# Turning the second residual with early fp32 identity products and three bf16 factor diagonals

**Profiler page.** How to read it: one execution, slowest core, us unless ns; L and a number is a source line. 1 busy time by engine, 2 the same in 40 slices (tenths; PEclk the granted TensorE clock), 3 DMA queues, 4 the chain that set the end, 5 groups by cost and what they waited for, 6 DMA issues and landing times.

```text
span 68.5 us, 1315 instructions; the slowest of 8 cores (67.9 to 68.5 us)
## 1 busy us (share of the span) xinstructions
PE 58.6 (85%) x431; PEld 36.1 (53%) x431; DVE 46.6 (68%) x122; ACT 39.5 (58%) x146; POOL 27.2 (40%) x42
## 2 busy tenths in 40 slices
PE   4994997799979797998998999997999998988530
PEld 1332665555636365934565878764655453354300
DVE  0057889967998986996699528468998944192350
ACT  0710329999996969692894104999999311041100
POOL 6403003898999996300000700079678500003000
PEclk9999999999999999999999999999999999999999
DMA  0968899999971000000000000000000000000003
GB/s 0 269 73 179 209 353 410 416 347 257 319 287 54 0 5 0 0 0 0 10 0 0 0 0 0 0 0 0 0 0 10 0 0 0 0 0 0 0 20 133
DMA packets 2183, 5.74 MB, mean 84 GB/s; under 512 B 383, under 2 KB 832, under 8 KB 1922
## 3 DMA queue, kind: packets, MB, share of 16 engines
q1 hardware_dynamic: 1886, 5.52, 26.5%
q10 hardware_dynamic: 292, 0.15, 0.7%
HBM read 5.41 MB, written 0.26 MB: 83 GB/s over the span
## 4 chain that ended last, share of the span: by engine, by line
PE 52%; DVE 23%; ACT 7%; issue 5%; DMA 5%; POOL 3%; DVEq 1%
PE SC L216 10%; PE PT L235 6%; PE SC L348 6%; DMA x<-in_x 5%; DVE probt L713 4%; DVE nmax L702 4%; PE O L280 3%; PE O L332 3%; ACT prob L502 3%; PE SC L322 3%; PE A L280 2%; DVE bn L637 2%; POOL rs L905 2%; PE PT L482 2%; PE SC L405 2%
## 5 line engine op out<-in xcount | busy, mean ns | idle before, releaser
L504 ACT ACTIVATE prob<-SC,nmax 128x128 f32<-128x128 f32 x32 | 11.4, 461 | 2.8 <-DVE nmax L702 2.8
L702 DVE TENSOR_REDUCE nmax<-SC 128x4 f32<-128x512 f32 x16 | 10.7, 683 | 3.2 <-PE SC L216 3.1
L905 POOL TENSOR_TENSOR rs<-ve,halfm 128x1 f32<-128x1 f32 x4 | 2.3, 580 | 20.4 <-DVE ve L641 18.9
L502 ACT ACTIVATE prob<-SC,nmax 128x128 f32<-128x128 f32 x32 | 9.2, 469 | 2.0 <-DVE nmax L702 2.0
L910 POOL TENSOR_TENSOR prob<-prob,prec 128x512 f32<-128x512 f32 x7 | 7.2, 1041 | 7.1 <-DVE prec L707 7.1
L235 PE MATMUL PT<-w,prob 128*128 128x128 f32 x56 | 9.1, 286 | 0.9 <-POOL prob L910 0.4
L713 DVE COPY probt<-PT 128x512 f32<-128x512 f32 x14 | 9.5, 679 | 0.4 <-PE PT L235 0.3
L504 ACT ACTIVATION_READ_ACCUMULATOR prob<-SC,nmax 128x1 f32 x32 | 9.3, 301 | 0.0
L235 PEld LDWEIGHTS PT<-w,prob 128*128 128x128 f32 x56 | 5.9, 140 | 4.9 <-ACT prob L502 1.7
L192 PE MATMUL SC<-warm_src 128*128 128x512 bf16 x19 | 6.0, 465 | 0.9 <-POOL warm_src L947 0.9
L216 PE MATMUL SC<-k,q 64*128 64x256 f32 x32 | 4.3, 399 | 0.5 <-ACT prob L502 0.5
(11 more groups left out here) (176 smaller groups left out, 113.2 us busy)
## 6 DMA issues: line engine op xcount, KB each, us to landing
wf<-in_wf SPq DMA_DIRECT2D x2, 512.0 KB, 9.0
wq<-in_wq SPq DMA_DIRECT2D x1, 1024.0 KB, 10.7
wo<-in_wo SPq DMA_DIRECT2D x1, 1024.0 KB, 12.3
wkv<-in_wkv SPq DMA_DIRECT2D x1, 512.0 KB, 10.4
wlow<-in_wlow SPq DMA_DIRECT2D x1, 272.0 KB, 12.3
x<-in_x SPq DMA_DIRECT2D x1, 256.0 KB, 3.4
ctxn<-in_ctxn SPq DMA_DIRECT2D x1, 256.0 KB, 8.9
ctxt<-in_ctxt SPq DMA_DIRECT2D x1, 256.0 KB, 10.6
```

The source lines that it names most:

```text
L502: last = act.activation(out, src, ACT.Exp, bias=nmax[:, n, h:h + 1])
L504: last = act.activation(out, src, ACT.Exp, bias=nmax[:, n, h:h + 1], accum_out=psum_[:, n - BANKS, h:h + 1])
L702: dve.tensor_reduce(nmax[:, n, :], SC[n % S_BANKS][:, :].rearrange("p (h j) -> p h j", h=BH), AX_X, ALU.max, negate=True).then_inc(S["nmax ...
```

**Timings so far.**

| | before |
|---|---|
| time, median of 3 | 70.67 (70.6 to 70.82) |
| profiled execution: its own time | 70.7 |
| its span, slowest core (others 67.9 to 68.5) | 68.5 |
| granted TensorE clock of the cores | 0.99 to 1.0 |
| busy PE / DVE / ACT / POOL | 58.6 / 46.6 / 39.5 / 27.2 |
| chain that ended last | PE 52%, DVE 23%, ACT 7% |

**Task.**

```python
x = x + tanh(g_xattn[0]) * L0_xattn(layernorm(x), ctx)     # attention in windows of 128, gelu, Wo
x = x + tanh(g_ffn[0])   * L0_ffn(layernorm(x))            # fp8 product, the output rounded to fp8 as well
x = x + tanh(g_xattn[1]) * L1_xattn(layernorm(x), ctx)     # 32 heads, 8 key heads; rmsnorm(.) @ wq.T are the queries
x = x + tanh(g_ffn[1])   * L1_ffn(layernorm(x))            # low rank, 8 experts, router; A and Wr are "wlow"
# L0_ffn: out = fp8(a @ b.T / s_out) * s_out
```

**Patch.** Each chunk of the turned residual is now a sum in PSUM. An fp32 product of `yd` with the identity opens it, early in TensorE's list; three bf16 products of `zq` with diagonals `gidb` close it. The diagonals hold the factor split into three bf16 parts: GpSimd splits it (`facb`, `facr`), ScalarE writes the diagonals. The mean of `wlow` is one product over a sum of its four chunks, which GpSimd adds up first. Chunks of the query products move: three of the second product's now stand ahead of the first one's mean and of RSB. One more chunk of the weight mean stands behind the fp8 product instead of ahead of it, the warm-up products go from 3 to 1 and from 2 to 0, and one of the fp8 transposes' banks changes. `x2` itself is still made, for the statistics and the next residual.

```diff
-YQT = [SC[1], PT[1]]
+YQT = [PT[0], PT[1]]
 # TensorE
+def xht_mm(c):
+    at = slice(c * P, (c + 1) * P)
+    for part in range(3):
+        last = mm(XHT[c // 2][:, c % 2 * P:(c % 2 + 1) * P], zq[:, at], gidb[:, part, :], start=False,
+                  stop=c % 2 == 1 and part == 2)
+    if c % 2 == 1:
+        last.then_inc(S["xht_mm"], 1)
 keys1_mm(0)
+keys1_mm(1)
 pe.wait_ge(S["wog"], 1)
...
-for c in range(2):
-    wq1_mean_mm(c)
-warm(3, A)
+wq1_mean_mm(0)
+for c in range(NCH):
+    pe.wait_ge(S["yd"], c // 2 + 1)
+    mm(XHT[c // 2][:, c % 2 * P:(c % 2 + 1) * P], yd[:, c * P:(c + 1) * P], ident, start=c % 2 == 0, stop=False)
+warm(1, A)
...
-for c in range(2, NCH):
+for c in range(1, NCH):
     wq1_mean_mm(c)
-pe.wait_ge(LD["wlow"], 16)
-for c in range(NCH):
-    last = mm(WLOW_MEAN[:, 0:LOW + EXPERTS], share[:, :], wlow[:, c, :], start=c == 0, stop=c == NCH - 1)
-last.then_inc(S["wlow_mean"], 1)
-warm(2, O)
-for c in range(NCH):
-    pe.wait_ge(S["x2"], c // 2 + 1)
-    last = pe.transpose(XHT[c // 2][:, c % 2 * P:(c % 2 + 1) * P], x2[:, c * P:(c + 1) * P], ident)
-    if c % 2 == 1:
-        last.then_inc(S["xht_mm"], 1)
-q1_mm(0)
-q1_mm(1)
+pe.wait_ge(S["wsum"], 2)
+mm(WLOW_MEAN[:, 0:LOW + EXPERTS], share[:, :], wsum[:, 0, :], start=True, stop=True).then_inc(S["wlow_mean"], 1)
+pe.wait_ge(S["gidb"], 3)
+pe.wait_ge(S["zq"], 1)
+for c in range(NCH):
+    xht_mm(c)
+for c in range(NCH):
+    q1_mm(0, c)
+for c in range(3):
+    q1_mm(1, c)
+q1_mean(0)
+pe.wait_ge(S["rs"], 3)
+mm(RSB[:, 0:P], rs[:, 2:3].to_broadcast([P, P]), ident, start=True, stop=True).then_inc(S["rsb_mm"], 1)
+q1_mm(1, 3)
+q1_mean(1)
 score_pair(BANKS)
 # ScalarE, ahead of the fp8 product's za
-act.wait_ge(S["fac"], 5)
+for part in range(3):
+    if part > 0:
+        act.wait_ge(S["facr"], part)
+    else:
+        act.wait_ge(S["fac"], 5)
+    scale = fac[:, F_GOUT:F_GOUT + 1] if part == 0 else facr[:, part - 1:part]
+    act.activation(gidb[:, part, :], ident, ACT.Copy, scale=scale).then_inc(S["gidb"], 1)
 # GpSimd
 weight_clip(NCH - 1)
+pool.wait_ge(LD["wlow"], 16)
+pool.tensor_tensor(wsum[:, :, :], wlow[:, 0:2, :], wlow[:, 2:4, :], ALU.add).then_inc(S["wsum"], 1)
+pool.wait_ge(S["wsum"], 1)
+pool.tensor_tensor(wsum[:, 0, :], wsum[:, 0, :], wsum[:, 1, :], ALU.add).then_inc(S["wsum"], 1)
 root(1)
+pool.wait_ge(S["fac"], 2)
+for part in range(2):
+    rest = fac[:, F_GOUT:F_GOUT + 1] if part == 0 else facr[:, 0:1]
+    if part == 1:
+        pool.wait_ge(S["facr"], 1)
+    pool.tensor_scalar(facb[:, part:part + 1], rest, 1.0, None, ALU.mult).then_inc(S["facb"], 1)
+    pool.wait_ge(S["facb"], part + 1)
+    pool.tensor_tensor(facr[:, part:part + 1], rest, facb[:, part:part + 1], ALU.subtract).then_inc(S["facr"], 1)
 root(2)
```

More of the change, by code:

```diff
@@ L80, in flamingo_block @@
         wkv1 = sb("wkv1", [P, NCH, 2 * P]); wq1 = sb("wq1", [P, NCH, DM]); wo1 = sb("wo1", [P, NCH, DM])
-        wlow = sb("wlow", [P, NCH, LOW + EXPERTS]); wup = sb("wup", [P, DM])
+        wlow = sb("wlow", [P, NCH, LOW + EXPERTS]); wsum = sb("wsum", [P, 2, LOW + EXPERTS]); wup = sb("wup", [P, DM])
         ident = w0[:, IDN:IDN + P]
@@ L112, in flamingo_block @@
         q1 = sb("q1", [P, REP, P])
-        rsb = sb("rsb", [P, P]); k1b = sb("k1b", [P, BH, P]); v1 = sb("v1", [P, KV, SLOT])
+        rsb = sb("rsb", [P, P]); gidb = sb("gidb", [P, 3, P], BF16); facb = sb("facb", [P, 2], BF16); facr = sb("facr", [P, 2]); k1b = sb("k1b", [P, BH, P]); v1 = sb("v1", [P, KV, SLOT])
         o1 = sb("o1", [P, REP, P]); x3 = sb("x3", [P, DM])
@@ L135, in flamingo_block @@
         SIZE3, G0 = PT[1], [SC[3], SC[2]]
-        Y, YQT, Z, XHT, XLT, UP = [SC[1], SC[0]], [SC[1], PT[1]], [A, SC[2]], [SC[1], SC[0]], [A, O], [SC[2], PT[1]]
+        Y, YQT, Z, XHT, XLT, UP = [SC[1], SC[0]], [PT[0], PT[1]], [A, SC[2]], [SC[1], SC[0]], [A, O], [SC[2], PT[1]]
         QP1, O1 = [A, O], [A, O]
@@ L141, in flamingo_block @@
                                           "wq1", "wo1", "wlow", "wup")}
-        S = {n: sem(n) for n in """warm_set zeroed wq1_mean wmean mud wlow_mean wlow_c rsb_mm rsb mrow bn mv ve rs gain inv fac lim bqs identb erow
+        S = {n: sem(n) for n in """warm_set zeroed wq1_mean wmean mud wsum wlow_mean wlow_c rsb_mm rsb facb facr gidb mrow bn mv ve rs gain inv fac lim bqs identb erow
              xln0 k0_mm q0_mm k0 q0 v0_mm v0 kv1_mm v1 k1b ws wa wm wt wt_dve wu wu_dve wq8 wq1
@@ L324, in wq1_mean_mm, with q1_mm, q1_mean @@
                     last.then_inc(S["wq1_mean"], 1)
-            def q1_mm(rep):
-                if rep >= 2:
+            def xht_mm(c):
[5 more added lines that the diff above has]
+                    last.then_inc(S["xht_mm"], 1)
+            def q1_mm(rep, c):
+                if rep >= 2 and c == 0:
                     pe.wait_ge(S["q1"], rep - 1)
-                at = slice(rep * P, (rep + 1) * P)
-                for c in range(NCH):
+                if rep == 0:
                     pe.wait_ge(S["xht"], c // 2 + 1)
[L332 to L341, removed]
+                mm(QP1[rep % 2][:, 0:P], wq1[:, c, rep * P:(rep + 1) * P], xht[:, c, :], start=c == 0, stop=False)
+            def q1_mean(rep):
+                if rep == 0:
+                    pe.wait_ge(S["wmean"], 1)
+                    pe.wait_ge(S["mud"], 1)
+                mm(QP1[rep % 2][:, 0:P], wmean[:, rep * P:(rep + 1) * P], mud[:, :], start=False, stop=True)\
+                    .then_inc(S["q1_mm"], 1)
             def wo_mm(rep):
@@ L406, in _ @@
                     .then_inc(S["y_mm"], 1)
-            for c in range(1, NCH):
+            for c in range(2, NCH):
                 keys1_mm(c)
@@ L431, in _ @@
                 last.then_inc(S["z_mm"], 1)
-            for c in range(2, NCH):
+            for c in range(1, NCH):
                 wq1_mean_mm(c)
-            pe.wait_ge(LD["wlow"], 16)
+            pe.wait_ge(S["wsum"], 2)
+            mm(WLOW_MEAN[:, 0:LOW + EXPERTS], share[:, :], wsum[:, 0, :], start=True, stop=True)\
+                .then_inc(S["wlow_mean"], 1)
+            pe.wait_ge(S["gidb"], 3)
+            pe.wait_ge(S["zq"], 1)
             for c in range(NCH):
-                last = mm(WLOW_MEAN[:, 0:LOW + EXPERTS], share[:, :], wlow[:, c, :], start=c == 0, stop=c == NCH - 1)
-            last.then_inc(S["wlow_mean"], 1)
-            warm(2, O)
+                xht_mm(c)
             for c in range(NCH):
-                pe.wait_ge(S["x2"], c // 2 + 1)
-                last = pe.transpose(XHT[c // 2][:, c % 2 * P:(c % 2 + 1) * P], x2[:, c * P:(c + 1) * P], ident)
-                if c % 2 == 1:
-                    last.then_inc(S["xht_mm"], 1)
-            q1_mm(0)
-            q1_mm(1)
+                q1_mm(0, c)
[6 more added lines that the diff above has]
+            q1_mean(1)
             score_pair(BANKS)
-            q1_mm(2)
+            for c in range(NCH):
+                q1_mm(2, c)
+            q1_mean(2)
             score_pair(BANKS + 2)
-            q1_mm(3)
+            for c in range(NCH):
+                q1_mm(3, c)
+            q1_mean(3)
             for n in range(BANKS, 2 * BANKS):
@@ L967, in _ @@
             weight_clip(NCH - 1)
+            pool.wait_ge(LD["wlow"], 16)
+            pool.tensor_tensor(wsum[:, :, :], wlow[:, 0:2, :], wlow[:, 2:4, :], ALU.add).then_inc(S["wsum"], 1)
+            pool.wait_ge(S["wsum"], 1)
+            pool.tensor_tensor(wsum[:, 0, :], wsum[:, 0, :], wsum[:, 1, :], ALU.add).then_inc(S["wsum"], 1)
             root(1)
+            pool.wait_ge(S["fac"], 2)
[5 more added lines that the diff above has]
+                pool.wait_ge(S["facb"], part + 1)
+                pool.tensor_tensor(facr[:, part:part + 1], rest, facb[:, part:part + 1], ALU.subtract)\
+                    .then_inc(S["facr"], 1)
             root(2)
```

**Effect.** New time over old: 0.9919, so faster.

The changed kernel takes 70.19 us (median of 4 runs, 70.0 to 70.24) against 70.69 (70.6 to 70.82): ratio 0.9919, 95% interval 0.9900 to 0.9939. It is faster by 0.50 us, and lies inside the range that was forecast.

The account below looks back on a forecast made before the run. One chain over several engines stays, and TensorE's second query product and mean end last before the scores. 70.67 - 0.6 (earlier scores) - 0.1 (shorter warm-up) = 69.97, taken as 70.05 for leakage; range 69.55 to 70.7 us.

Parts of the forecast that it names:

- The chain up to the root stays: From zq (35.75) through DVE's residual and statistics to POOL's root, unedited; broadcast at 38.48, first scaled query again near 39.61.
- TensorE free near 36.0 and the copy perhaps 0.3 earlier: After three weight-mean chunks (0.94 each) and one low rank mean (about 0.25); copy to xht had started at 36.80.
- Seven chunks of query product and one mean fit before the root is ready and the broadcast starts: On TensorE, after the twelve bf16 products: seven query products and one mean done before the broadcast at 38.48.
- Behind the broadcast about 0.5 of TensorE's work instead of 1.3, and the scores wait for the scaled query: One chunk and one mean remain on TensorE; scores start near 39.7 instead of 40.31, a gain of 0.6.
- A shorter warm-up lets the fp8 transposes start 0.1 earlier, and the time gains 0.1: TensorE's fp8 transposes may start 0.1 earlier with fewer warm-up products; 0.1 us taken off the time.
- The way to a slower end: POOL's additions delay its root (28.62) by 0.5, bf16 products at twice their time delay the broadcast 0.4: 71.0; slower 0.12.

**Why the prediction was right, and where it missed.**

Measured: 70.69 before, 70.19 after, ratio 0.9919 (0.9900 to 0.9939); a second measurement gave 0.9925 (0.9906 to 0.9944). Forecast were 70.05, with a range of 69.55 to 70.7, and faster. The side held and the time lies in the range; two steps of the sum did not hold, and one term was missing. The positions below are of core 7 unless they are said to be of core 3, whose trace the forecast used; in the kernel before it runs 0.14 behind core 7.

**The main cause.** On every core the second attention's scores start 0.38 us earlier relative to the stage's start (13.39 instead of 13.77 us behind the first product that adds the attention's output to the residual), and from the scores to the end everything takes as long as before (28.30 and 28.28 on core 7; 28.26 to 28.49 and 28.23 to 28.44 over the cores). Three things make it, and each is needed. First, TensorE starts the query products 0.40 earlier (36.70; was 37.10), since the residual is turned from the early identity products and the quantized result `zq` and no longer from the finished sum. Second, it no longer stops for the inverse root of the row statistics with a second product still to make: three of that product's chunks and the first one's mean (0.67 + 0.22) are done ahead of the broadcast. The third is the single low rank mean. By the chains TensorE is through with the two query products at 39.43 where it had been at 40.17: 0.40 from the earlier start, 0.34 from not running dry for the root. The scores cannot take all of these 0.74, for they wait for the first scaled query, which ends at 39.62. With only TensorE's order put back the scores were at 13.77 as before and the kernel took 70.61 us (ratio 0.9971, 0.9953 to 0.9988), a gain that is not the scores'; with the order kept and the residual turned from the finished sum again they were at 13.83 and the kernel took 70.74 us, as long as before (ratio 0.9995, 0.9978 to 1.0013). With four low rank products in place of the single one the scores came at 13.97, ratio 1.0000 (0.9983 to 1.0017). The two warm-up products dropped from the same list had taken 0.60; no run put them back alone, so their share is not shown.

**The chain up to the root stays: held.** The root starts at 37.74 before and 37.72 after.

**TensorE free near 36.0 and the copy perhaps 0.3 earlier: held, a little early.** The three weight-mean chunks took 0.86 each, not 0.94 (the 1.88 for two holds the time that the first takes to come through, once), and the low rank mean 0.23; by the chain TensorE went over to the bf16 products at 35.78, or 35.92 in core 3's positions. The copy of the turned residual started at 36.27 instead of 36.66. The twelve bf16 products took 0.83 from the first's start to the last's end; one lasts 0.219, so they followed one another at 56 ns ((0.83 - 0.219) / 11), though each loads its own weights. The Trainium skill (TensorE: Matmul & The Clock Gate, section Back-to-back issue gap) gives about 81 ns for each pair of weight load and 128-column matmul in a stream, and about 56 for a matmul alone. The trace goes with the second figure for pairs too, and it decides.

**Seven chunks of query product and one mean fit before the root is ready and the broadcast starts (38.48 on core 3, 38.34 on core 7): this is the step that failed.** They ran until 38.76 by the chain, and the root had been ready since 38.29. The prediction asserted that they fit and did not add them up: seven chunks and a mean at 0.22 each are 1.76, and with 0.29 for the first to come through it is 2.05 from 36.70 on. The broadcast started 0.25 late, so the first scaled query was 0.15 later than before (39.33 instead of 39.18) where the prediction left it unmoved. TensorE runs its list in order, and a ready root did not let the broadcast pass. The Trainium skill says so too (the same page, section Step-by-step: what each phase is for): matmuls stay in program order, and only weight loads are drawn ahead. That is how 0.6 became 0.38: the first scaled query was 0.15 late and the scores with it, and 0.07 was never there, since the forecast took the scores of before at 40.31 from the chain, where the timeline of core 3 has 40.24 (on core 7 40.17 and 40.10).

**Behind the broadcast about 0.5 of TensorE's work instead of 1.3, and the scores wait for the scaled query: held.** It was 0.45 instead of 1.33, done at 39.43; the query ended at 39.62 and the scores started at 39.72.

**Was the late broadcast worth mending? Hardly.** With one more chunk and the first mean behind the broadcast instead of ahead, it was back at its old place and the first query at its old time, yet the scores gained only 0.06 and the kernel took 70.21 us (ratio 0.9921, 0.9898 to 0.9945). Expected before that run were 0.15 to 0.25, and that missed too: TensorE idles 0.29 for the query in one order, and in the other it finishes its own work just as late. The list from the turning to the scores is full by now.

**A shorter warm-up lets the fp8 transposes start 0.1 earlier, and the time gains 0.1: this step failed too, it was worth nothing.** The first transpose started 0.44 earlier (30.77, was 31.21), but the second half of its input is rounded by VectorE at 30.99 to 31.41 in both kernels. The later half of the fp8 product started at 32.37 and 32.39, and its rounded result `zq` at 35.30 and 35.31.

**The way to a slower end: not met.** GpSimd's two sums took 0.76 and 0.47 and left it idle for 0.27 before its root, where it had idled 1.57; the root began at 28.47 as against 28.48. The forecast had given the twelve bf16 products no time of their own, so "twice" it cannot be judged; the broadcast was late by 0.25, for the reason above. Its 71.0 is 70.67 + 0.5 + 0.4 - 0.6, with the reordering's gain kept whole and not in part.

**The missing term.** 0.13 us of the gain lies outside the span: the execution's time less the longest core span is 2.15 to 2.17 on average before and 2.01 to 2.03 with the change. In the kernel before with only the added GpSimd and ScalarE work it is 2.01 as well, with nothing gained inside the span. So it goes with the added work on those two engines or with the four tiles and four semaphores added for it; which of them, and by what means, was not tried. With it the sum is 0.38 + 0.13 = 0.51, and 0.50 was measured. That the forecast gain of 0.62 came so near is in part luck: 0.6 came as 0.38, 0.1 as nothing, and 0.13 was not foreseen.

**What to carry to other kernels.**

Work can be moved into an engine's wait only as far as its inputs arrive early and its list ahead is short; here early turning, a shorter list and the new order belong together: with any one of the three taken out the scores came no earlier than before (13.83 without the early turning, 13.97 with the longer list, 13.77 with the old order, as against 13.77 before), so such a change is priced as one. Before placing an urgent small product in an in-order list, add up all that stands ahead of it, from the moment at which that work can start. Once the chain of waits shows one engine almost without gaps, look to its amount of work first: here moving a chunk and a mean behind the broadcast moved the scores by 0.06, and 0.70 of added work moved them by 0.58.

**What the runs showed of the hardware.**

- Twelve bf16 products of 128x128, each with its own weight load of 95 to 98 ns, followed one another at 56 ns at a granted clock of 1.00, so the loads overlap the products and one another. Three parts cost 0.83 us for four chunks, where four fp32 transposes had also taken 0.83 from first to last, split by their wait for the sum's halves.
- GpSimd's tensor_tensor took 0.76 us for 272 fp32 columns and 0.47 us for 136: 0.29 for the 136 more, which would leave 0.18 of each as a fixed part (an estimate from these two). The same line gives 1.27 for 512 columns, and 1.27 was measured there. It does not hold for a single column, where subtracts took 0.30 and 0.36 us, multiplies 0.24 and 0.40, the power 0.56.
- The time outside the longest core span moved by 0.13 to 0.16 us with the work added to GpSimd and ScalarE (and its tiles and semaphores), and stayed so in every kernel that had it; what makes it is open. A difference of some tenths of a per cent can lie where no timeline shows it.
